# A gated unit's down products: two of four transposes moved behind the first one, and its last-tile wait moved inside it

**Profile.** One profiled execution on the slowest core, in us unless ns is written; L12 is line 12 of the kernel. 1 busy time (PEld: TensorE's weight loads), 2 busy tenths in 40 slices (PEclk: granted clock), 3 DMA queues, 4 the chain that ended last, 5 costly groups with the idle time before them and its releaser, 6 DMA issues. The chain is left out here.

```text
span 2022.4 us, 40991 instructions
## 1 busy us (share of the span) xinstructions
PE 1879.8 (93%) x17262; PEld 1441.6 (71%) x17262; DVE 1130.8 (56%) x2156; ACT 778.0 (38%) x1292; POOL 805.9 (40%) x641
## 2 busy tenths in 40 slices
PE   7999999999999999999999999399779997599995
PEld 6777777777777777777777777277567876499995
DVE  4537556556557557557557557555755233355553
ACT  3224434443443443443444435231244220366663
POOL 2117676676676676676676760000000000100001
PEclk9999999999999999999999999699889996799998
DMA  6122122122122122122122101310040005799993
GB/s 205 58 84 74 34 74 74 42 70 74 44 68 74 48 64 78 47 61 79 47 60 74 54 1 34 104 52 1 1 148 25 1 1 214 274 365 360 361 358 109
DMA packets 107945, 201.96 MB, mean 100 GB/s; under 512 B 8977, under 2 KB 46161, under 8 KB 102657
## 3 DMA queue, kind: packets, MB, share of 16 engines
q1 hardware_dynamic: 106304, 195.13, 28.8%
q0 software_dynamic: 1472, 4.40, 0.7%
HBM read 184.80 MB, written 14.70 MB: 99 GB/s over the span
## 5 line engine op out<-in xcount | busy, mean ns | idle before, releaser
L278 POOL TENSOR_TENSOR total<-total,probT 128x512 f32<-128x512 f32 x392 | 503.5, 1284 | 231.6 <-ACT probT L326 207.4
L407 DVE TENSOR_REDUCE negm<-bank 128x1 f32<-128x512 f32 x512 | 327.0, 686 | 181.5 <-PE bank L532 177.1
L388 DVE TENSOR_TENSOR probT<-bank,shift 128x512 f32<-128x512 f32 (+1 forms) x512 | 291.6, 616 | 215.4 <-PE bank L544 215.4
L326 ACT ACTIVATE probT<-probT 128x1024 f32<-128x1024 f32 x256 | 271.2, 1059 | 227.1 <-DVE probT L388 214.2
L320 ACT ACTIVATE v<-bank 128x512 f32<-128x512 f32 x128 | 76.4, 597 | 474.0 <-PE bank L507 474.0
L254 POOL TENSOR_TENSOR ctx_lo<-ctx_raw,ctx_hi 128x512 fp32r<-128x512 f32 x124 | 160.8, 1296 | 171.8 <-ACT ctx_hi L303 167.8
L562 PEld LDWEIGHTS bank<-probT,v 128*32 128x32 f32 x4096 | 104.0, 109 | 94.0 <-ACT probT L326 92.0
L507 PE MATMUL bank<-ctx_hi,wkv_hi 128*128 128x512 f32 x512 | 152.8, 420 | 11.3 <-ACT ctx_hi L303 11.3
L544 PEld LDWEIGHTS bank<-q,k 32*128 32x128 f32 x4096 | 126.0, 186 | 46.1 <-issue 44.1
L1330 POOL MEMSET zero_sb<- 128x512 f32 x1 | 0.5, 525 | 393.3 <-POOLq L1100 393.3
L507 PE MATMUL bank<-wkv_hi,ctx_hi 128*128 128x512 f32 x512 | 152.3, 419 | 0.0
(11 more groups left out here) (240 smaller groups left out, 2797.2 us busy)
## 6 DMA issues: line engine op xcount, KB each, us to landing
w_sb<-w SPq DMA_DIRECT2D x10, 4096.0 KB, 14.0
w_sb<-w SPq DMA_DIRECT2D x40, 1024.0 KB, 6.3
ctx_raw<-ctxT SPq DMA_DIRECT2D x124, 256.0 KB, 3.2
bias<-bias_table SPq DMA_DIRECT2D x32, 512.0 KB, 5.0
shift<-bias_table SPq DMA_DIRECT2D x32, 512.0 KB, 5.0
slots<-zero_sb SPq DMA_DIRECT2D x17, 256.0 KB, 3.1
down_w<-down SPq DMA_DIRECT2D x11, 256.0 KB, 2.7
xslot<-slots SPq DMA_DIRECT2D x11, 256.0 KB, 9.1
```

The lines of the kernel that those rows point to most:

```text
L278: pool.tensor_tensor(total[:, g], total[:, g], part, ALU.add).then_inc(add_step, 1)
L326: act.activation(pT[:, u % 2, j:j + 2], pT[:, u % 2, j:j + 2], ACT.Exp).then_inc(exp_done, 1)
L388: dve.tensor_tensor(pT[:, u % 2, j, i0:], sc[:, i0:], shift[:, g, j].unsqueeze(1).broadcast_to([P, ST - i0, T]), ALU.add).then_inc(shifted, 1)
L407: dve.tensor_reduce(negm[:, c, h:h + 1], sc[:], AX.X, ALU.max, negate=True).then_inc(max_done, 1)
```

**Old kernel.**

- median of 3 runs: 2026.01 us (2022.97 to 2026.1)
- profiled execution: 2024.19 us; its span, first to last instruction, 2022.4 us
- PE busy: 1879.8 us, 93% of the span, 17262 products and transposes
- DVE busy: 1130.8 us, 56%
- ACT busy: 778.0 us, 38%
- POOL busy: 805.9 us, 40%
- TensorE's mean granted clock: 0.963

**Computes.**

```python
h2 = _rmsnorm(x, ln2_w)
mlp = jax.nn.silu(h2 @ gate_w.T) * (h2 @ up_w.T) @ down_w.T      # gate_w, up_w: 1408 x 512; down_w: 512 x 1408
return x + mlp
```

**Change tried.** PE's order between the halves becomes: transposes of blocks 4 and 5; down of block 0; transposes of blocks 6 and 7; down of blocks 1 to 3. The order in the second half stays. DVE's order follows: `hT_lo` of blocks 4 and 5, the addition of block 0, `hT_lo` of blocks 6 and 7, the additions of blocks 1 to 3. In both halves the first down block's wait is cut in two: before its first product PE waits for all but the last of the half's `a_lo_done`, and before the 31st, the first that reads the last tile, for the last one. The wait for all of `down_lo_done` stays ahead of the first product. ACT and SP are unchanged. The functions now take a block instead of a half; cut to its core:

```diff
@@ DVE
+                def narrowed(b):
+                    dve.wait_ge(down_mm, b + 1)
+                    dve.tensor_tensor(x_res[:, b, :], bank[6 + b % 2][:], x_res[:, b, :], ALU.add).then_inc(down_out, 1)
...
-                    tokens(half)
...
-                    if half:
-                        down_out_of(0)
+                    else:
+                        tokens(HALF)
+                        tokens(HALF + 1)
+                        narrowed(0)
+                        tokens(HALF + 2)
+                        tokens(HALF + 3)
+                        for b in range(1, HALF):
+                            narrowed(b)
@@ PE
-                def narrow(half):
-                    pe.wait_ge(a_lo_done, (half + 1) * IT)
-                    pe.wait_ge(down_lo_done, IT)
-                    for b in range(half * HALF, (half + 1) * HALF):
...
+                def narrow(b):
+                    if b >= 2:
+                        pe.wait_ge(down_out, b - 1)
+                    cols = slice(b % HALF * T, (b % HALF + 1) * T)
+                    for i in range(IT):
+                        if b % HALF == 0 and i in (0, IT - 1):
+                            pe.wait_ge(a_lo_done, b // HALF * IT + (IT - 1 if i == 0 else IT))
+                            pe.wait_ge(down_lo_done, IT)
...
                     if half == 0:
-                        turn(1)
-                    narrow(half)
+                        turn(HALF)
+                        turn(HALF + 1)
+                        narrow(0)
+                        turn(HALF + 2)
+                        turn(HALF + 3)
+                        for b in range(1, HALF):
+                            narrow(b)
+                    else:
+                        for b in range(HALF, B):
+                            narrow(b)
```

More of the change, by code:

```diff
@@ L1176, in weights @@
                     sub.then_inc(gu_lo_done, 1)
-                def tokens(half):
-                    for b in range(half * HALF, (half + 1) * HALF):
[L1180 to L1192, removed]
+                def tokens(b):
+                    dve.wait_ge(h_hi_done, b + 1)
+                    for c in range(DC):
+                        cols = slice(b % HALF * T, (b % HALF + 1) * T)
+                        sub = dve.scalar_tensor_tensor(out=hT_lo[:, c, cols], in0=bank[b % 2][:, c * T:(c + 1) * T],
+                                                       scalar=ln2[:, c:c + 1], in1=hT_hi[:, c, cols].bitcast(F32),
+                                                       op0=ALU.mult, op1=ALU.subtract)
+                    sub.then_inc(h_lo_done, 1)
@@ L1194, in _ @@
+                def narrowed(b):
+                    dve.wait_ge(down_mm, b + 1)
+                    dve.tensor_tensor(x_res[:, b, :], bank[6 + b % 2][:], x_res[:, b, :], ALU.add).then_inc(down_out, 1)
                 for half in range(2):
-                    tokens(half)
                     if half == 0:
+                        for b in range(HALF):
+                            tokens(b)
                         weights(0)
-                    if half:
-                        down_out_of(0)
+                    else:
[6 more added lines that the diff above has]
+                            narrowed(b)
@@ L1213, in _ @@
                                           ALU.subtract).then_inc(a_lo_done, 1)
-                down_out_of(1)
+                for b in range(HALF, B):
+                    narrowed(b)
             @block.tensor
             def _(pe):
[L1218 to L1225, removed]
@@ L1240, in _, with turn @@
-                turn(0)
+                def turn(b):
+                    pe.wait_ge(scaled, b + 1)
+                    if b >= 2:
+                        pe.wait_ge(h_lo_done, b - 1)
+                    for c in range(DC):
+                        mm = pe.transpose(bank[b % 2][:, c * T:(c + 1) * T], z[:, b, c * P:(c + 1) * P], ident[:])
+                    mm.then_inc(turned, 1)
+                def narrow(b):
+                    if b >= 2:
+                        pe.wait_ge(down_out, b - 1)
+                    cols = slice(b % HALF * T, (b % HALF + 1) * T)
+                    for i in range(IT):
+                        if b % HALF == 0 and i in (0, IT - 1):
+                            pe.wait_ge(a_lo_done, b // HALF * IT + (IT - 1 if i == 0 else IT))
+                            pe.wait_ge(down_lo_done, IT)
+                        for k, (a, w) in enumerate(((aT_hi, down_hi[:]), (aT_lo, down_hi[:]), (aT_hi, down_lo[:]))):
+                            mm = pe.matmul(bank[6 + b % 2][:], a[:, i, cols], w[:, i, :],
+                                           start=(i == 0 and k == 0), stop=(i == IT - 1 and k == 2))
+                    mm.then_inc(down_mm, 1)
@@ L1241, in _ @@
+                for b in range(HALF):
+                    turn(b)
                 for half in range(2):
```

**Forecast.** PE's order was taken to bound the gated unit, with two stops and the lower clock behind them. Savings of 5.16 and 4.67 us, 9.8 together, took 2026.0 to 2016.2 us, range 2011.5 to 2020.5.

**Effect.** The edit saved 0.52% of the run time.

| | before | changed |
|---|---|---|
| median of 4 runs | 2026.03 us (2022.97 to 2026.1) | 2014.87 us (2013.35 to 2016.06) |
| profiled execution / its span | 2024.19 / 2022.4 us | 2015.79 / 2014.0 us |
| first place: start of block 4's transposes to the next gate and up product | 38.22 us | 33.13 us |
| second place: end of the last gate and up product's turn to the end of the last addition | 35.49 us | 30.81 us |
| end of the last addition to the end of the span | 335.9 us | 335.9 us |

The ratio of the runs is 0.9948, with a 95% interval of 0.9931 to 0.9965: 7 to 14 us faster. In the traces the two places give 5.09 and 4.68 us, 9.77 together. The span fell by 8.4 only, because the start of block 4's transposes, ahead of everything that was changed, comes 1.37 us later than before (1554.30 against 1552.93).

A forecast was written before the change was run, and what follows sets the result against it.

The forecast's parts named there:

- The first place: Between the halves: PE's stop of 4.60 us shrinks to 1.07, ended by the low down weights; 5.16 us saved.
- The waits at the 31st product: Inside blocks 0 and 4: last low part ready 4.9 and 3.9 us before PE needs it, so no cost.
- The second place: Ahead of the second half's down products: 2.95 us of stop and 1.72 of lower clock go; 4.67 us saved.
- The clock in the stop that stays: Between the halves: 1.07 us of stop keeps the upper clock, since 2.23 us kept it and 2.80 lost it.
- The rival's own reason: Between the halves: transposes don't hold the clock, the stop counts 1.9 us, clock falls; costs 1.72 us, chance 0.14.
- Given back behind the barrier: Expert phase: weight transfers set its pace, so PE's being early doesn't count; time 2023 to 2026, chance 0.06.
- the scatter that the prediction expected there: First expert's products: the point where the clock rises may shift by up to 2.7 us, worth 1.3 us either way.

The follow-up runs named there:

- the trace with the filled stops: Kernel before, with 40 and 26 transposes whose result nobody reads put in its two stops; 2020.32 us in one run, 3.5 under the kernel before.
- the kernel without this stop: Changed kernel with ACT's splits of the down weights moved ahead of its wait for the tile's products; 2008.28 us, ratio 0.9923 to the kernel before.

**Why the prediction was right.**

- **The first place, 5.16 us forecast, 5.09 measured.** The mechanism was as told: the stop that stays was forecast at 1.07 and became 1.15, and the low down weights end it. That the sum meets to 0.07 us is in part luck, as two terms were off and cancel: I charged the transposes of blocks 6 and 7 with 1.03 us, the time until the last one is through the array, but the next product starts 0.79 after the first of them. In its place the first products behind a change of work are slower: 7.61 us for block 0's 33 products and 22.54 for the other 99, 0.21 more than at the plain distance of 0.2268.
- **The waits at the 31st product, zero.** No idle time at either, and 168 further waits, over both halves, cost nothing that shows.
- **The second place, 4.67 forecast, 4.68 measured.** The mechanism holds, but 1.72 of it is not a fixed price: it is what the kernel before paid in the execution that was profiled. Forecast and measurement both start from that one trace, so their meeting says nothing about the price. With nearly the same stop, 2.85 us, the kernel with the new order alone paid nothing: its second place takes 33.78 us (1649.64 to 1683.42). By these two traces the cut is worth 3.0 us there where the clock is kept (33.78 - 30.81) and 4.7 where it is lost; how often each happens was not measured. The ratios of the runs (0.9984 for the order alone, 0.998 for the cut wait alone, 0.9948 for both) don't split it any finer.
- **The clock in the stop that stays.** Kept, as forecast, in all four traces that have it (1.15 us each). But my reason for it was wrong. I read 2.23 us kept and 2.80 lost as the two sides of a limit. A stop of 1.79 lost the clock, and one of 2.85 kept it. So there is no such limit to be on the safe side of. What speaks for a stop of 1.15 us is only that no trace here shows a stop under 1.79 us, standing by itself, that lost the clock. The rival's own reason, that transposes don't hold the clock, is against the trace with the filled stops.
- **Given back behind the barrier.** It was not: 335.9 us from the last addition to the end, in both traces. Over all ten traces this stretch lies between 335.3 and 337.2 us, so the scatter that the prediction expected there exists.
- **Scatter.** The prediction says that PE is idle in two places only inside the gated unit. That was a misreading: the earlier trace rows is a third, in the first half's gate and up products, which I took as unchanged. Their code is, but their time moved by 2.0 us through the stop at the third tile, which ends on a transfer and may lose the clock. So the profiled execution came out 1.4 us over its forecast of 2014.4, and the median 1.3 under its 2016.2. The clock is a chance there too: in the other eight traces with this stop, 1.21 to 2.42 us long, it stayed at 1.00. The stop of 3.13 us in the retention phase is another such place, worth 1.8 us. On the last chip the five runs of the kernel without this stop lie within 0.5 us, the five of the changed kernel within 1.6, and the nine of the kernel before within 4.5. That stops with an uncertain clock make much of this spread fits all three, but it was not measured by itself.

**What to carry to other kernels.**

Where an engine's order has a wait for all of a set, look at which instruction first reads the last member, and at which of several waits there ends last: when one is moved, the next one, here that of the weight split, is what remains, and it can be read from the trace of before. A stop of PE has two prices, its length and a possible stretch of lower clock behind it. The second is a chance and not a term: write it as a range, and prefer the edit that removes the stop altogether, which gave the steadier time too in the one kernel that shows it.

**What was not expected of the hardware.**

- The granted clock behind a stop of one and the same length, 1.79 us, was 0.50 once and 1.00 once in one execution. Over the traces, lost: stops of 1.79, 2.19, 2.59, 2.80, 3.04 and 4.60 us, and that of 3.13 seven times. Kept: 1.15, 1.4, 1.79, 1.21 to 2.42 (at the third tile) and 2.85 us, and that of 3.13 three times.
- Transposes alone, 0.11 us apart with two pauses of 0.24 and 0.41, held the clock at 1.00 over 7.06 us, in one trace. In the routing phase, transposes and small products at 0.50 did not raise it in 4 us of a busy PE. Holding and raising need not want the same; which work would raise it was not tried.
